# Softmax in a windowed-attention loop: subtraction pass on VectorE, or the maximum as ScalarE's bias

## The edit

VectorE's maximum is taken with the sign turned, and its subtraction over 1024 columns, with the drain ahead of it, is left out. ScalarE's one exponential over 1024 columns becomes 16 over 64 columns, each with its own column of the negated maxima as bias.

```diff
             def exponentials(n):
 
                 act.wait_ge(s_ready, n + 1)
-                act.activation(s_sb[:, :, :], s_sb[:, :, :], ACT.Exp).then_inc(p_ready, 1)
+                for i in range(NS):
+                    ins = act.activation(s_sb[:, i, :], s_sb[:, i, :], ACT.Exp, bias=mx[:, i:i + 1])
+                ins.then_inc(p_ready, 1)
...
                 dve.drain()
-                dve.tensor_reduce(mx[:, :], s_sb[:, :, :], AX_X, ALU.max)
-                dve.drain()
-                dve.tensor_tensor(s_sb[:, :, :], s_sb[:, :, :], mx[:, :].unsqueeze(2).broadcast_to([P, NS, QK]),
-                                  ALU.subtract).then_inc(s_ready, 1)
+                dve.tensor_reduce(mx[:, :], s_sb[:, :, :], AX_X, ALU.max, negate=True).then_inc(s_ready, 1)
```

## What the kernel has to compute

```python
dots = jnp.einsum('wnqd,wnkd->wnqk', q, kw) * SCALE      # 64 x 64 per window and head
dots = dots + bias.transpose(2, 0, 1)[None]
attn = jax.nn.softmax(dots, axis=-1)
out = jnp.einsum('wnqk,wnkd->wnqd', attn, vw)
```

## Baseline

| what | value |
|---|---|
| median of 3 runs | 6813.91 us (6810.95 to 6815.48) |
| profiled execution | 6812.08 us, span 6810.3 us |
| granted TensorE clock, mean | 0.817 |
| TensorE matmul busy | 4694.4 us (69%) |
| VectorE busy | 4301.5 us (63%) |
| ScalarE busy | 2602.5 us (38%) |
| GpSimd busy | 4391.9 us (64%) |

### Its profile

How to read it: one execution, slowest core, us unless ns; L and a number is a source line. 1 busy time by engine, 2 the same in 40 slices (tenths; PEclk the granted TensorE clock), 3 DMA queues, 4 the chain that set the end, 5 groups by cost and what they waited for, 6 DMA issues and landing times.

```text
span 6810.3 us, 154383 instructions
## 1 busy us (share of the span) xinstructions
PE 4694.4 (69%) x62060; PEld 2603.1 (38%) x62061; DVE 4301.5 (63%) x5672; ACT 2602.5 (38%) x4591; POOL 4391.9 (64%) x4258
## 2 busy tenths in 40 slices
PE   2344368887888788878887888788888888882100
PEld 2232234444444444444444444444444444442000
DVE  3545467777777777777777777777777773442221
ACT  1111134444444444444444444444444443441001
POOL 2777777777777777777777777777777760000530
PEclk8555579997999799978997998789989987886555
DMA  3122122212221222122212221212221110004127
GB/s 106 28 56 59 33 58 61 63 37 62 60 60 40 64 59 60 41 65 54 60 45 65 54 60 45 65 48 60 51 52 36 36 33 24 6 7 165 53 64 225
DMA packets 339324, 394.85 MB, mean 58 GB/s; under 512 B 78296, under 2 KB 213848, under 8 KB 337240
## 3 DMA queue, kind: packets, MB, share of 16 engines
q1 hardware_dynamic: 202968, 241.20, 11.8%
q0 software_dynamic: 135680, 143.93, 9.3%
HBM read 231.15 MB, written 152.11 MB: 56 GB/s over the span
## 4 chain that ended last, share of the span: by engine, by line
PE 39%; POOL 17%; DVE 16%; issue 10%; DVEq 6%; DMA 5%; ACT 5%; PEldq 1%; SPq 1%; ACTq 0%; PEld 0%; POOLq 0%
POOL big L561 15%; PE ps L1395 11%; PE ps L1406 7%; PE ps L1415 5%; PE ps L1429 4%; PE ps L1302 3%; PE ps L1333 2%; POOL big L582 2%; DVEq L993 2%; ACT big L711 2%; PE ps L1381 2%; DVE big L1020 2%; ACT big L692 2%; DVE big L992 2%; DVE big L986 1%
## 5 line engine op out<-in xcount | busy, mean ns | idle before, releaser
L561 POOL DMA_INDIRECT big<-kv_table,big x4096 | 4242.1, 1036 | 1354.2 <-issue 1244.0
L1395 PE MATMUL ps<-big,cst 32*64 32x256 f32 x18432 | 968.6, 430 | 294.7 <-ACT big L692 137.0
L1020 DVE TENSOR_TENSOR big<-big,ps 128x512 f32<-128x512 f32 x1152 | 722.9, 683 | 663.8 <-PE ps L1395 660.1
L692 ACT ACTIVATE big<-ps 128x512 f32<-128x512 f32 x1152 | 605.1, 597 | 1083.6 <-PE ps L1395 1079.9
L1395 PEld LDWEIGHTS ps<-big,cst 32*64 32x64 f32 x18432 | 515.3, 146 | 868.0 <-issue 812.6
L1406 PE MATMUL ps<-big,wgt 128*128 128x512 f32 x1152 | 719.2, 715 | 1.6 <-issue 1.6
L644 ACT ACTIVATE big<-big 128x1024 f32<-128x1024 f32 x256 | 270.6, 1057 | 909.0 <-DVE big L986 908.9
L1415 PE MATMUL ps<-big,wgt 128*128 128x512 f32 x1152 | 539.9, 616 | 31.8 <-DVE gm L862 22.3
L956 DVE TENSOR_TENSOR big<-big 128x1024 f32<-128x1024 f32 x256 | 314.0, 1227 | 349.8 <-DMA big<-kv_table,big 329.9
L1429 PE MATMUL ps<-big 64*32 64x144 f32 x16384 | 400.0, 332 | 119.5 <-DVE big L1029 70.1
L1343 PE MATMUL ps<-cst,big 128*128 128x128 f32 x2048 | 327.0, 312 | 217.4 <-ACT big L644 217.2
(11 more groups left out here) (151 smaller groups left out, 6503.8 us busy)
## 6 DMA issues: line engine op xcount, KB each, us to landing
kv_table<-big SPq DMA_DIRECT2D x64, 1024.0 KB, 6.7
big<-kv_table,big POOLq DMA_INDIRECT x4096
big<-x SPq DMA_DIRECT2D x128, 256.0 KB
xn_dram<-big SPq DMA_DIRECT2D x8, 2112.0 KB
y_dram<-big SPq DMA_DIRECT2D x65, 256.0 KB, 2.0
x_dram<-big SPq DMA_DIRECT2D x64, 256.0 KB
big<-y_dram SPq DMA_DIRECT2D x32, 512.0 KB, 4.2
big<-x_dram SPq DMA_DIRECT2D x32, 512.0 KB, 5.5
```

Source lines behind the costliest of these rows:

```text
L561: pool.indirect_dma_start(gat[:, n % GB, s, :], None, kv_entries[m % 2], bass.IndirectOffsetOnAxis(ap=idx[:, j * NS + s:j * NS + s + 1], a ...
L692: act.activation(wide[:, r], ps[:, bank["wide", e * KG + r], :], ACT.Copy).then_inc(wide_ev, 1)
L1020: dve.tensor_tensor(samp.rearrange("p (b m k) s -> p m b k s", b=NB, m=KG)[:, r, b:b + 2, k], wide[:, r].rearrange("p (b s) -> p b s", b=2 ...
L1395: ins = pe.matmul(ps[a * 64:(a + 1) * 64, bank[name, e * KG + r], b * NQ * PP:(b + 1) * NQ * PP] .rearrange("p (q s) -> p q s", s=PP), c(n ...
```

## On the chip

The kernel needs nearly the same time, 0.26% more.

The changed kernel takes 6827.34 us (median of 21 runs, 6813.47 to 6863.17), the kernel before 6812.18 us (median of 21, 6798.55 to 6825.22). The ratio is 1.0026 with a 95% interval of 1.0018 to 1.0034: 15 us slower, where 70 us faster were forecast. The profiled execution of the changed kernel is the slowest of the 21 (6863.17 us), so its trace overstates the loss by some 35 us; the medians say how much was lost, and the trace is read for where the time lies.

What follows compares the result with a forecast made beforehand. GpSimd's gathers bound the kernel to about 900 us, then the chain through TensorE, VectorE and ScalarE. About 0.8 us per quad, 55 times (45 us), plus 25 us from GpSimd made 70 us: 6745 us, range 6670 to 6860.

Steps and rivals of the forecast that it cites:

- Two paces: Attention loop: GpSimd's gathers set the chain up to about 900 us; TensorE, VectorE and ScalarE for some 219 steps afterwards.
- the forecast for GpSimd: First 37 steps: gathers no longer slowed beside the subtraction, put at 0.65 us over steps, 25 us gained.
- taking 1.3 us off VectorE shortens the chain: Each step: leaving out the 1.22 us subtraction and a drain removes 1.3 us of VectorE.
- The price of 16 exponentials: ScalarE, each step: 16 instructions of 64 columns estimated at 3.4 us, replacing one pass of 1.06 us.
- the later exponentials just fit: Two of a quad's four steps: TensorE waits 1.5 to 1.9 us for VectorE behind the transposes; 0 to 0.3 us lost each.
- the two steps where VectorE is the chain: Two of a quad's four steps: VectorE 1.3 us earlier, transposes 1.1 later, about 0.4 to 1.0 us gained each.
- The way to the other side: Exponentials without overlap, 5 us for 16, delay transposes: about 3 us per quad, near 6980 us; slower by over 0.2%: 0.22.

## Afterwards

### Why the prediction was wrong

The main cause of the measured outcome: the 16 exponentials of 64 columns take 3.92 us per step, and so TensorE's transposes end after VectorE's division instead of before it, in 213 of 218 steps where it had been 20. That gave back 117 us, against the 102 us that leaving out the subtraction gained. With the subtraction left out and one exponential of 1024 columns the kernel took 6710.27 us; with the whole change but 8 exponentials of 128 columns 6709.89 us; with 16 of 64, the change itself, 6827.34 us. That it is the arrival of TensorE's input and not ScalarE's time is shown by two more: with 6 exponentials that nobody reads behind the 8, ScalarE as busy as in the changed kernel, 6711.49 us; with the 16 handed over in two halves of 8, 6746.05 us.

A step's place in a group of four is given by the slot of its transposes (0, 3, 6 or 9). The room is the time from the end of the transposes to the start of the next step's queries, averaged over all such steps from step 36 on; the other columns say what the change moved, in us, counted from the step's bias addition.

| slot | room before | exponentials start earlier by | transposes end later by | division ends earlier by | queries start later by |
|---|---|---|---|---|---|
| 0 | 2.43 | 0.52 | 2.83 | 0.31 | 0.34 |
| 3 | 1.04 | 0.62 | 1.59 | 0.01 | 0.50 |
| 6 | 1.48 | 0.49 | 2.85 | 0.08 | 1.30 |
| 9 | 0.77 | 1.31 | 0.96 | 1.31 | 0.12 |

- **Two paces, GpSimd's gathers up to about 900 us and the three other engines after: right.** At step 36 the changed kernel was 16.9 us ahead. With the subtraction replaced by a second reduction of the same length, which leaves VectorE's time as it was, the kernel took 6792.63 us against 6818.74, 26 us less, and 19.5 us of it were there at step 36; the forecast for GpSimd was 25 us.
- **That taking 1.3 us off VectorE shortens the chain: right.** With the subtraction left out and the single exponential kept, the kernel gained 102 to 108 us, 25 of them in the first 36 steps of that trace.
- **The price of 16 exponentials, 3.4 us: too low.** They take 3.92 us, 0.245 us each (3.92 / 16). The spacing was taken from a pair of another form (from PSUM, with another function), 0.21 us. Half a microsecond is missing here: between 2.44 us (8 exponentials) and 3.92 us (16) an added microsecond cost 117 / 1.48 = 79 us over the kernel on average, so that half microsecond is worth some 40 us of the 85 between forecast and measurement, an estimate from these two runs that takes the cost as even between them.
- **That at two of every four steps "the later exponentials just fit", 0 to 0.3 us lost each: this is the step that failed.** The room was put at 1.5 to 1.9 us. That is the wait of one kind of step only (slot 6: 1.91 us at 2453.18 and 1.53 at 2537.02); at the other it was 1.14 us, and over all steps the two kinds had 1.48 and 1.04. The transposes ended 2.85 and 1.6 us later, where at most 2.0 had been expected, because the exponentials take 2.9 us more and started only 0.5 to 0.6 us earlier although the subtraction of 1.3 us was gone. So the queries started 1.3 and 0.5 us later.
- **That the two steps where VectorE is the chain gain 0.4 to 1.0 us each: wrong too, by the same comparison.** The row used for it did not allow the gain in the queries: the transposes ended at 2471.05 and the queries waited 1.00 us, until 2472.05, so transposes that come 1.1 us later end just after that. Measured, the queries started 0.12 us later in such steps (slot 9) and 0.34 in the others (slot 0), because the transposes now ended after a division that came 1.31 and 0.31 us earlier. VectorE was ready earlier, and TensorE could not use it.
- **A term that was missing: late transposes are also slow ones.** TensorE idles until the exponentials are done, and after that it often has the lower clock. Of the 220 steps from step 36 on, 82 had their transposes at a granted clock of 0.50 (1.2 GHz) after the change, 25 before; there the eight take 1.94 us, else 1.22 on average (1.08 before). After the change TensorE had idled 2.9 us on average ahead of the 82, and 1.5 ahead of the others. How much of the 117 us this is was not separated: with 8 exponentials it was 46 steps, so an estimate is (82 - 46) x (1.94 - 1.08) = 31 us, if all of it lay on the path. The windows on a step of each kind after the change (us, busy time of each engine, granted clock, share of DMA, GB/s), the first with the transposes that started at 2466.04 after 1.19 us of idle time, the second with those of 2484.64 after 2.75 us:

```profile
2466.00:2467.20 1.20, 1.16 (x13) 1.03 (x15) 1.13 (x2) 0.54 (x3) 1.01 (x1) 1.00 0.13 26
...
2484.60:2486.60 2.00, 1.96 (x10) 1.66 (x12) 1.83 (x4) 0.48 (x2) 1.70 (x2) 0.50 0.16 31
```

- **The way to the other side named the right place, with the wrong condition.** It was said that the exponentials would have to run without overlap, 5 us for 16, to make the kernel slower, and then by some 165 us. They do overlap (339 ns for one, 245 ns from one to the next), and 3.92 us were enough for a loss of 15 us.

On the price of the exponentials, the Trainium skill, ScalarE: Activation LUTs, section "What ACT_TABLE_LOAD costs", puts an activation whose bias is a column at about 280 ns + 0.833 ns per column and says that neighbours overlap by about 93 ns. An estimate by that page is 280 + 53 - 93 = 240 ns for each of 64 columns, 3.9 us for 16, and 294 ns for each of 128, 2.4 us for 8. The runs agree: 3.92 and 2.44 us.

### What to carry to other kernels

Work that moves from a busy engine to an idle one costs nothing only while it ends before the other thing that the next step waits for; that room has to be read at every kind of step, over all its repetitions, and not off one. Once another wait ends last, the busy engine's savings bring nothing more there. Here 16 small exponentials took 2.9 us more than one to save 1.3 us of subtraction, and the kernel lost 15 us; 8 of 128 columns cost nothing, but take one maximum for two groups, which leaves the second group without its own. Where the small instructions have to stay, handing their results over in two halves (6746.05 us, 70 us under the kernel before) kept about two thirds of the gain of the subtraction, because the engine behind them starts before the last one is done.

### What the runs showed of the hardware

- GpSimd's gathers are held up by VectorE's subtraction and hardly by its reduction. Of the 265 gathers issued within a subtraction, which reads two operands from SBUF, 177 took over 1.2 us, and the average of all was 1.46 us. Of the 246 issued within the reduction that took its place, which lasts as long, 13 took over 1.2 us, and the average was 0.97 us. The mean over 4096 gathers fell from 1036 to 996 ns when the one replaced the other. The Trainium skill, SBUF — State Buffer, section "SBUF: two separate sides", says that an operation of VectorE with two SBUF inputs holds the port pair that GpSimd's reads need until it ends; the two runs agree with it.
- The maxima with the sign turned cost as much as without, 1220 ns.
- An exponential over 64 columns with a column as bias took 339 ns, and the next one started 245 ns after it; one over 128 columns took 393 ns.
- The two halves of this change do not add up: +223 us for one and -108 us for the other, and +15 us for both, as the engines wait for whichever comes last.
